# GpSimd's subtraction for the lower half of the gelu tails waits for two casts instead of one

## The diff under test

The wait ahead of GpSimd's subtraction asks for both casts of this half-batch, where it asked for the first. The subtraction itself reads and writes what it did; no other wait changes.

```diff
             def tails(b, tp):
 
-                need(pool, g_head, 2 * (2 * b + tp) + 1)
+                need(pool, g_head, 2 * (2 * b + tp + 1))
                 nc.gpsimd.tensor_tensor(g_parts[:, 1, :HC // 2, :], g_raw[:, :HC // 2, :],
                                         g_parts[:, 0, :HC // 2, :].bitcast(F32), ALU.subtract).then_inc(g_low, 1)
```

## What the kernel has to compute

```python
def butterfly(y, weights, dim):
    for stage in range(weights.shape[0]):
        s = 2 ** stage
        nb = dim // (2 * s)
        yr = y.reshape(*lead, nb, 2, s)
        a, b = yr[..., 0, :], yr[..., 1, :]
        w = weights[stage].reshape(nb, s, 2, 2)
        na = w[..., 0, 0] * a + w[..., 0, 1] * b
        nb2 = w[..., 1, 0] * a + w[..., 1, 1] * b
        y = jnp.stack([na, nb2], axis=-2).reshape(*lead, dim)
    return y

def ffn(x):                                   # 256 -> 1024 -> 256
    h = butterfly(x @ W_exp + b_exp, up_weights, 1024)
    h = gelu(h + up_bias)
    return butterfly(h, down_weights, 1024) @ W_con + b_con + down_bias

def attn(x):                                  # 16 heads of 16
    q, k, v = heads(x @ Wq.T + bq), heads(x @ Wk.T + bk), heads(x @ Wv.T + bv)
    q, k = rope(q), rope(k)
    p = softmax(q @ k.T / sqrt(16))
    return (p @ v) @ Wo.T + bo

xn = layernorm(x)
x + attn(xn) + ffn(xn)
```

## Baseline

| | before |
|---|---|
| time, median of 3 (lowest to highest) | 814.5 us (812.76 to 817.5) |
| profiled execution: its time, its span | 817.3 us, 815.5 us |
| busy: PE, DVE, ACT, POOL | 708.8 (87%), 596.3 (73%), 456.5 (56%), 173.2 us (21%) |
| mean granted clock of TensorE | 0.931 |
| chain that ended last: PE, DVE, issue, ACT, POOL | 57%, 16%, 12%, 11%, 1% |
| L748, VectorE's casts of the heads, 32 | 37.6 us busy, mean 1198 ns |
| L429, GpSimd's subtractions, 16 | 40.8 us busy, mean 2552 ns |
| L672, VectorE's row maxima, 512 | 325.0 us busy, mean 677 ns |

### Its profile

The page is one execution under the profiler, slowest core; times in us unless marked ns, Lnnn a source line. Parts: engine busy times, 40 slices in busy tenths (PEclk is TensorE's granted clock), DMA queues, the critical chain, the costliest instruction groups (busy, mean ns, idle before and its releaser), DMA issues.

```text
span 815.5 us, 13343 instructions
## 1 busy us (share of the span) xinstructions
PE 708.8 (87%) x4240; PEld 421.0 (52%) x4240; DVE 596.3 (73%) x1053; ACT 456.5 (56%) x817; POOL 173.2 (21%) x107
## 2 busy tenths in 40 slices
PE   3369868899998998899998998899899999889896
PEld 2235434564565555565565554555465546545554
DVE  5989977678865988678867887678867886676431
ACT  2625755636664566636665575646664675557550
POOL 4000231202412032302412052202311151200220
PEclk9757988999898999999999998999999999999878
DMA  9330011310240003310241003310241014100100
GB/s 335 118 119 1 2 52 53 118 41 2 105 139 30 17 1 129 116 39 1 103 143 39 1 13 118 116 39 1 104 142 40 2 46 143 55 19 2 53 1 26
DMA packets 31331, 53.47 MB, mean 66 GB/s; under 512 B 2996, under 2 KB 16820, under 8 KB 30020
## 3 DMA queue, kind: packets, MB, share of 16 engines
q1 hardware_dynamic: 18864, 39.90, 13.8%
q10 hardware_dynamic: 12436, 13.17, 4.9%
HBM read 14.72 MB, written 4.19 MB: 23 GB/s over the span
## 4 chain that ended last, share of the span: by engine, by line
PE 57%; DVE 16%; issue 12%; ACT 11%; DMA 1%; POOL 1%; DVEq 1%; SPq 0%; ACTq 0%; POOLq 0%
PE banks L957 13%; PE banks L1043 11%; PE banks L968 9%; PE banks L1022 8%; DVE row_max L672 6%; PE banks L931 6%; PE banks L1034 4%; ACT arena L529 3%; ACT arena L522 2%; PE banks L946 2%; ACT L529 2%; ACT arena L496 1%; DVE g_parts L748 1%; ACT qk_raw L511 1%; DVE stats L614 1%
## 5 line engine op out<-in xcount | busy, mean ns | idle before, releaser
L522 ACT ACTIVATE arena<-banks 128x512 f32<-128x512 f32 x512 | 276.6, 597 | 198.4 <-PE banks L1034 197.0
L672 DVE TENSOR_REDUCE row_max<-banks 128x1 f32<-128x512 f32 x512 | 325.0, 677 | 56.8 <-PE banks L1022 55.4
L1022 PE MATMUL banks<-stack 48*128 48x512 f32 x512 | 157.3, 521 | 50.5 <-DVE row_max L672 37.9
L1043 PE MATMUL banks<-arena 128*32 128x512 f32 x1024 | 146.0, 644 | 0.0
L1034 PE MATMUL banks<-stack 50*128 50x512 f32 x512 | 127.8, 427 | 10.0 <-ACT arena L522 9.0
L1022 PEld LDWEIGHTS banks<-stack 48*128 48x128 f32 x512 | 61.1, 193 | 141.8 <-DVE row_max L672 86.3
L957 PEld LDWEIGHTS banks<-xT_now,w_up 128*128 128x128 f32 x768 | 102.5, 202 | 45.0 <-DVE shift L685 10.7
L957 PE MATMUL banks<-xT_now,w_up 128*128 128x256 f32 x768 | 115.8, 303 | 6.0 <-DVE shift L685 2.6
L968 PEld LDWEIGHTS banks<-w_down,g_parts 128*128 128x128 f32 x768 | 96.6, 196 | 18.5 <-issue 12.0
L968 PE MATMUL banks<-w_down,g_parts 128*128 128x256 f32 x768 | 103.1, 292 | 2.4 <-ACT arena L496 2.4
L496 ACT ACTIVATE arena<-banks,gelu_bias 128x256 f32<-128x256 f32 x128 | 53.8, 471 | 71.6 <-PE banks L957 71.6
(11 more groups left out here) (82 smaller groups left out, 549.8 us busy)
## 6 DMA issues: line engine op xcount, KB each, us to landing
stack<-qk_parts SPq DMA_DIRECT2D x128, 192.0 KB
xT_now<-xT SPq DMA_DIRECT2D x8, 1024.0 KB, 8.1
arena<-x_d ACTq DMA_DIRECT2D x8, 512.0 KB, 3.5
out_d<-arena ACTq DMA_DIRECT2D x16, 256.0 KB, 3.2
x_in<-x_d ACTq DMA_DIRECT2D x7, 512.0 KB, 7.9
stack<-shift SPq DMA_DIRECT2D x128, 4.0 KB
fold_b<-w_exp_b_d SPq DMA_DIRECT2D x1, 1028.0 KB, 12.4
con_a<-w_con_d ACTq DMA_DIRECT2D x1, 1024.0 KB, 4.7
```

What stands on the lines that cost most here:

```text
L522: nc.scalar.activation(probs[:, kb % 2, 2 * pair + parity, :], ring_b[:, u % RING_B, :], ACT.Exp, scale=SCALE).then_inc(exp_done, 1)
L672: nc.vector.reduce_max(row_max[:, g % 2, parity, pair, qb:qb + 1], ring_a[:, u % RING_A, :], AX.X).then_inc(max_done, 1)
L1022: nc.tensor.matmul(ring_a[:, u % RING_A, :], stack[r:r + PROD, g, 0, slot, qb * P:(qb + 1) * P], stack[r:r + PROD, g, 1, slot, :], start=T ...
L1043: mm = nc.tensor.matmul(ps_o[32 * i:32 * i + 2 * HD, :], v_ones[:, kb, head_of(g, i), :], probs[:, kb % 2, i, :], start=kb == 0, stop=kb = ...
```

## Timing with the edit

New time over old: 0.9731, so faster.

| | before | after |
|---|---|---|
| time, median (lowest to highest), 4 runs each | 813.63 us (810.88 to 817.5) | 792.11 us (790.86 to 793.1) |
| ratio, 95% interval | | 0.9731 (0.9687 to 0.9776) |
| profiled execution: its time, its span | 817.3 us, 815.5 us | 790.86 us, 789.0 us |
| TensorE busy, 4,240 matmuls in both | 708.8 us | 696.0 us |
| VectorE busy | 596.3 us | 579.6 us |

The kernel became 21.5 us faster, 2.7% (813.63 - 792.11). All ratios are taken over fast runs and are not quotients of the medians shown; one slow run, 821.04 us in the experiment that holds VectorE by other work, counts in that kernel's median and not in its ratio.

The account below looks back on a forecast made before the run. TensorE was taken as held by VectorE's casts before the row maxima. 1.79 us less 0.15 and a little, say 1.5 us, over 8 batches gave 814.5 - 12 = 802.5 us; forecast 803.5 us for first and last batch, range 799 to 810.

Parts of the forecast that it names:

- The mechanism: First half-batch of each batch: VectorE's second cast waits out GpSimd's subtraction; after the change 0.69 us, ending 2.03 us earlier.
- The second half-batch: GpSimd already waits for the second cast there; the later start costs perhaps 0.15 us, passed on to VectorE's own subtraction.
- The feared waits: VectorE's next addition and transpose meet the later subtraction or await GpSimd's normalisation; 1.64 us per batch moves there, about 816 us.
- the sum: Per batch 1.79 us less 0.15 and a little, say 1.5 us; over 8 batches 12 us, giving 802.5 us.
- a little for the next limit: Unsized deduction per batch for the score and exp engines meeting the next limit, within the 1.5 us per batch.

## Looking back

### Why the prediction gave the right direction and too small a gain

**The mechanism held.** Each batch does its gelu in two half-batches, and in each of them VectorE makes two casts and GpSimd one subtraction. The prediction said that the second cast of the first half-batch waits for GpSimd's whole subtraction (2.72 us long, ending 0.56 us after it), and would take 0.69 us and end 2.03 us earlier. After the change all 32 casts take 0.68 to 0.70 us, and TensorE's next score matmul no longer waits for the row maximum behind the cast (1.79 us before). With the subtraction cut into two instructions and the early wait kept, the cast took 1.64 us and the kernel 799.84 us: the cast waits for one instruction of GpSimd, not for all. The Trainium skill, page "SBUF — State Buffer", section "Who interferes with whom", says that VectorE and GpSimd share a pair of SBUF ports as an exclusive lock, held for a whole instruction by whichever issued first; the 2.72 and 1.64 us agree.

**The second half-batch was read rightly, but for the last batch.** It was put at a small cost, 0.15 us a batch, because GpSimd already waited there for the second cast (its subtraction took 2.76 us, and 2.38 after the change). VectorE's subtraction behind it took some 0.22 us more in seven batches, and 2.04 us less in the last, where it now started ahead of GpSimd's. With the change in the first half-batches alone the kernel took 790.23 us, as fast as with both within the spread of the runs (792.11 us).

**The feared waits behind it did not come.** The strongest way to no gain was that VectorE's next addition and transpose would wait for the later subtraction or for the normalisation behind it. The addition took 0.68 us in the middle of GpSimd's subtraction, the transpose 0.72 us as before, and the normalisation, no longer held by the cast, took 0.62 us instead of 1.06.

**The step that failed is the sum, which put the clock at nothing.** It counted TensorE's idle time of 1.79 us per batch, took 0.15 us and "a little for the next limit" off, and said 12 us, softened to 11. The idle time came back nearly whole: TensorE's wait for the row maxima fell by 14.1 us, 1.76 us a batch. What the sum left out is what that idle time did to the matmuls behind it. TensorE was busy for 2.21 of 4 us there, and in the next 4 us the granted clock was 0.74, part of them at 1.2 GHz instead of 2.4; elsewhere in that trace twelve matmuls that take 1.69 us took 2.93. With the change the clock over the 12 us from the start of GpSimd's subtraction is 1.00 in every batch but the first (0.72 to 0.86 before), and TensorE's busy time, on the same 4,240 matmuls, fell by 12.8 us. All its idle time together fell by 13.7 us, and the two make up the 26.5 us between the two traces, of which the medians show 21.5 (813.63 to 792.11 us). The Trainium skill, page "TensorE: Matmul & The Clock Gate", section "A second HAM failure mode: psum-queue depth-cycling", tells of a kernel with short and frequent idle gaps between groups of matmuls, whose clock alternates between its two levels. The 0.74 before and the 1.00 after agree with that, with one gap of 1.8 us a batch.

**The main cause of the measured gain** is thus VectorE's 2.03 us in each first half-batch, which cost twice: as idle time of TensorE and as lower clock behind it. With the change kept and VectorE held for 1.86 us by three extra maxima in its place, the kernel was back at 814.47 us, with TensorE waiting 1.54 us again and the clock at 0.72 to 0.86 in six of the seven batches after the first: with VectorE's time taken away again, the whole gain was gone. And with the kernel before left as it was, long cast included, but one product of TensorE computed twice in the idle time, it took 803.33 us instead of 813.65, with the clock at 1.00 there in all seven: the added work took the place of the idle time, and the clock's part, some 10 us, came back without the rest.

The size of the clock's part could have been estimated from the trace of the kernel before. Of the seven stretches of 12 us from the start of the subtraction in the first half-batches, three had a granted clock of 0.72 and four of 0.86. With one level half of the other, that is some 34 us at the lower one: 2 x 12 x (3 x 0.28 + 4 x 0.14). The twelve matmuls above lost 0.42 of their time there, (2.93 - 1.69) / 2.93. So the estimate is some 14 us, near the 12.8 us that came back.

### What to carry to other kernels

When VectorE and GpSimd both work out of SBUF, look for one instruction of VectorE with two lengths (here 0.69 and 2.72 us): the long one may be waiting out GpSimd's whole instruction, and starting the GpSimd one later, or cutting it in two, frees the engine that the kernel hangs on. When a change closes an idle gap of TensorE, look at the granted clock in the stretch behind the gap and add what the low level costs there to the gap itself; between the two traces here it nearly doubled the gain (13.7 and 12.8 us). Where the gap cannot be closed, work put into it may pay.

### What the runs showed of the hardware that was not expected

Matmuls whose result changes nothing made this kernel faster: 56 more of them took the time from 813.65 to 803.33 us, as TensorE's granted clock over the 12 us from the start of GpSimd's subtraction was 1.00 instead of 0.72 to 0.86 in the seven batches that have them.

Not every gap brought the low level: with VectorE held by three extra maxima, TensorE waited 1.54 or 1.55 us in each of seven batches, and in one of them the clock over the 12 us stayed at 1.00.

What GpSimd's subtraction holds up on VectorE depends on the instruction and on where its operands lie: a cast from SBUF to SBUF took 2.72 us instead of 0.69, a subtraction with both operands in SBUF 2.43 instead of 1.22, but an addition with one operand in PSUM took 0.68 us, as elsewhere, and maxima over SBUF 677 ns each, as those over PSUM do.
